# The first walk's rows kept in f32: one f32 matmul per tile in place of three bf16 ones on a split row

### What is the reference?

```python
out_deg = jnp.maximum(jax.ops.segment_sum(ones, s, num_segments=N), 1.0)
norm_src = (out_deg ** (-0.5))[:, None]
...
def _graph_conv(h, s, d, W, b, norm_src, norm_dst):
    h = h * norm_src
    m = jax.ops.segment_sum(h[s], d, num_segments=N)
    m = m * norm_dst
    return m @ W + b
...
h = _graph_conv(x, s, d, W1, b1, norm_src, norm_dst)
```

### What was edited?

`first_rows` stores the f32 rows straight from `sums_conv`: the table of the first walk has 512-byte f32 rows, the two buffers of split parts, the ScalarE copies and the two VectorE subtractions are gone, and the store of a segment waits for one VectorE multiplication. In the walk `conv1` alone, the gathered rows and the one-hot are f32, and one f32 matmul of 129 columns per tile takes the place of three bf16 matmuls of 128, 128 and 129 columns. The second walk keeps its split.

```diff
-        rows_conv = [nc.dram_tensor(f"rows_conv{i}", [NR, SPLIT * D], BF16).ap() for i in range(2)]
+        rows_conv = [nc.dram_tensor("rows_conv0", [NR, D], F32).ap(), nc.dram_tensor("rows_conv1", [NR, SPLIT * D], BF16).ap()]
...
-        split = SPLIT if kind == "conv" else 1
+        split = SPLIT if name == "conv2" else 1
...
-            of_rows = BF16 if kind == "conv" else F32
+            of_rows = BF16 if name == "conv2" else F32
...
-            part = [sb(f"first_part{g}", [P, SEG, SPLIT * D], BF16, scope) for g in range(2)]
-            left = [sb(f"first_left{g}", [P, SEG, D], F32, scope) for g in range(2)]
...
-                            act.copy(part[g][:, :, 0:D], sums_conv[:, here, 0:D]).then_inc(high_set.handle, 1)
...
-                            sp.dma_start(table[bass.ds((t * 2 + g) * SEG * P, SEG * P), :].rearrange("(b p) d -> p b d", p=P),
-                                         part[g][:, :, :]).then_inc(stored[g].handle, 16)
...
+                def body(t, first):
                     for g in range(2):
+                        here = bass.ds((t * 2 + g) * SEG, SEG)
+                        dve.tensor_tensor(sums_conv[:, here, 0:D], nodes[:, here, :], norm["src"][:, here].unsqueeze(2).to_broadcast([P, SEG, D]),
+                                          ALU.mult).then_inc(block_rows.handle, 1)
...
+                        sp.wait_ge(block_rows.handle, block_rows.at(t * 2 + g + 1))
+                        sp.dma_start(table[bass.ds((t * 2 + g) * SEG * P, SEG * P), :].rearrange("(b p) d -> p b d", p=P),
+                                     sums_conv[:, here, 0:D]).then_inc(stored[g].handle, 16)
...
-    walk("conv1", "dst", v["rows_conv"][0], SPLIT * D, "conv")
+    walk("conv1", "dst", v["rows_conv"][0], D, "conv")
```

More of the change, by code:

```diff
@@ L1570, in first_rows @@
         table = v["rows_conv"][0]
-        with ExitStack() as scope:
-            part = [sb(f"first_part{g}", [P, SEG, SPLIT * D], BF16, scope) for g in range(2)]
-            left = [sb(f"first_left{g}", [P, SEG, D], F32, scope) for g in range(2)]
[L1574 to L1609, removed]
-                            act.copy(part[g][:, :, 0:D], sums_conv[:, here, 0:D]).then_inc(high_set.handle, 1)
[L1611 to L1622, removed]
-                            sp.dma_start(table[bass.ds((t * 2 + g) * SEG * P, SEG * P), :].rearrange("(b p) d -> p b d", p=P),
-                                         part[g][:, :, :]).then_inc(stored[g].handle, 16)
-                    turns(sp, count, body)
-                    for g in range(2):
-                        sp.wait_ge(stored[g].handle, stored[g].at(16 * count))
@@ new lines, in first_rows, with _, body @@
+        with nc.Block() as block:
+            @block.vector
+            def _(dve):
+                dve.memset(sums_conv[:, :, D:], 1.0)
+                def body(t, first):
+                    for g in range(2):
+                        here = bass.ds((t * 2 + g) * SEG, SEG)
+                        dve.tensor_tensor(sums_conv[:, here, 0:D], nodes[:, here, :], norm["src"][:, here].unsqueeze(2).to_broadcast([P, SEG, D]),
+                                          ALU.mult).then_inc(block_rows.handle, 1)
+                turns(dve, count, body)
+            @block.sync
+            def _(sp):
+                def body(t, first):
+                    for g in range(2):
+                        here = bass.ds((t * 2 + g) * SEG, SEG)
+                        sp.wait_ge(block_rows.handle, block_rows.at(t * 2 + g + 1))
+                        sp.dma_start(table[bass.ds((t * 2 + g) * SEG * P, SEG * P), :].rearrange("(b p) d -> p b d", p=P),
+                                     sums_conv[:, here, 0:D]).then_inc(stored[g].handle, 16)
+                turns(sp, count, body)
+                for g in range(2):
+                    sp.wait_ge(stored[g].handle, stored[g].at(16 * count))
```

### What did one profiled run look like?

How to read it: one execution, slowest core, us unless ns; L and a number is a source line. 1 busy time by engine, 2 the same in 40 slices (tenths; PEclk the granted TensorE clock), 3 DMA queues, 4 the chain that set the end, 5 groups by cost and what they waited for, 6 DMA issues and landing times. The chain is left out here.

```text
span 13310.7 us, 290803 instructions
## 1 busy us (share of the span) xinstructions
PE 9935.7 (75%) x54305; PEld 6371.3 (48%) x54306; DVE 9002.8 (68%) x35800; ACT 4339.4 (33%) x15653; POOL 8536.2 (64%) x8833
## 2 busy tenths in 40 slices
PE   4645555558888898688888855777777588888887
PEld 4423333334444444444444424555555366666666
DVE  5566666666666666666666666777777677777777
ACT  0000000014444444333333312333333156666653
POOL 0067777766777777377777734777777177777750
PEclk9955555559999999799999976888988588888889
DMA  0133333322233233122222211222223234444430
GB/s 22 39 94 80 80 80 80 80 78 81 78 78 78 78 78 76 39 52 52 52 52 52 52 37 41 54 54 54 54 54 52 43 102 108 108 108 107 108 78 19
DMA packets 622431, 903.90 MB, mean 68 GB/s; under 512 B 309405, under 2 KB 448957, under 8 KB 622132
## 3 DMA queue, kind: packets, MB, share of 16 engines
q0 software_dynamic: 367040, 816.32, 24.5%
q1 hardware_dynamic: 255348, 87.11, 2.6%
HBM read 845.50 MB, written 59.83 MB: 68 GB/s over the span
## 5 line engine op out<-in xcount | busy, mean ns | idle before, releaser
L1397 DVE TENSOR_TENSOR sums<-sums,bank 128x128 f32 (+3 forms) x8800 | 2768.0, 315 | 2737.1 <-PE bank L1275 2505.4
L1184 POOL DMA_INDIRECT conv_got<-rows_conv,conv_record x3520 | 3398.2, 965 | 1285.7 <-issue 949.6
L1275 PE MATMUL bank<-conv_got,conv_hot 128*128 128x128 bf16 (+1 forms) x10560 | 1452.2, 261 | 995.2 <-issue 545.7
L1184 POOL DMA_INDIRECT cos_got<-rows_cos,cos_record x1760 | 1666.3, 947 | 813.6 <-issue 498.2
L1184 POOL DMA_INDIRECT msg_got<-rows_msg,msg_record x1760 | 1733.2, 985 | 672.4 <-issue 527.2
L1184 POOL DMA_INDIRECT gat_got<-rows_gat,gat_record x1760 | 1676.2, 952 | 543.0 <-issue 425.4
L1275 PEld LDWEIGHTS bank<-conv_got,conv_hot 128*128 128x128 bf16 x10560 | 770.5, 110 | 1823.3 <-issue 875.6
L1275 PE MATMUL bank<-gat_got,gat_hot 128*128 128x260 f32 x3520 | 1355.4, 472 | 37.5 <-DVE gat_got L1386 6.7
L1248 PE MATMUL bank<-sums,cos_hotT 128*128 x3520 | 948.6, 356 | 385.1 <-ACT cos_hotT L1438 268.6
L1275 PE MATMUL bank<-msg_got,msg_hot 128*128 128x128 f32 x3520 | 850.8, 324 | 303.5 <-DMA msg_got<-rows_msg,msg_record 223.7
L1460 ACT ACTIVATE gat_got<-gat_got 128x64 f32<-128x64 f32 x3520 | 1024.6, 341 | 0.0
(11 more groups left out here) (351 smaller groups left out, 20511.5 us busy)
## 6 DMA issues: line engine op xcount, KB each, us to landing
conv_got<-rows_conv,conv_record POOLq DMA_INDIRECT x3520
msg_got<-rows_msg,msg_record POOLq DMA_INDIRECT x1760
cos_got<-rows_cos,cos_record POOLq DMA_INDIRECT x1760
gat_got<-rows_gat,gat_record POOLq DMA_INDIRECT x1760
rows_gat<-gat_rows_rows SPq DMA_DIRECT2D x98, 130.0 KB, 2.0
rows_conv<-first_part SPq DMA_DIRECT2D x14, 672.0 KB, 4.4
conv_record<-records_dst SPq DMA_DIRECT2D x440, 16.0 KB
rows_cos<-cos_rows_rows SPq DMA_DIRECT2D x98, 65.0 KB, 1.9
```

Source lines behind the costliest of these rows:

```text
L1184: pool.indirect_dma_start(out=got[:, s, 0:width], out_offset=None, in_=rows, in_offset=bass.IndirectOffsetOnAxis(ap=record[s // HU][:, s % ...
L1275: ins = pe.matmul(bank[banks[s % len(banks)]][:, 0:right.shape[-1]], left, right, start=i == 0, stop=i == split - 1, skip_group_check=spli ...
L1397: dve.tensor_tensor(row, row, bank[banks[s % len(banks)]][:, 0:row.shape[-1]].unsqueeze(1), ALU.add).then_inc(added.handle, 1)
```

### How fast was the old version?

| | before |
|---|---|
| time, median of 3 runs | 13284.0 us (13280.8 to 13287.67) |
| the profiled execution's own time | 13312.84 us |
| its span | 13310.7 us |
| granted TensorE clock, mean | 0.835 |
| busy: TensorE, VectorE, GpSimd, ScalarE | 75%, 68%, 64%, 33% |

### What happened to the run time?

The kernel needs nearly the same time, 0.32% less.

The kernel after took 13239.83 us in the median (13238.52 to 13243.07), the kernel before 13280.86 us beside it: a ratio of 0.9968, with a 95% interval of 0.9958 to 0.9979, 41.0 us less. Both medians are of eight runs.

A forecast was written before the change was run, and what follows sets the result against it. GpSimd's gathers bound the walk, unchanged at 2200 us; the preparation, on the path with nothing overlapping it, falls from 68.6 to 32 us, 37 less: 13247 us, 13230 to 13264 in 8 of 10 cases.

The forecast's parts named there:

- the whole gain into writing the table: Preparation ahead of the first walk: 32 us in place of 68.6 from first multiplication to first gather, 37 us less.
- the copies and subtractions with their two buffers: Preparation before the change: this chain and the two part buffers hold back its 14 stores of 672 KB, within 68.6 us.
- The sum of the stage: Preparation after the change: 1 us to the first store, 25 of stores, 2 to land, 4 to first gather: 32 us.
- The 25 us: Stores of the preparation: 6.4 MB take as long as the load of x, some 24.7 us.
- The two small terms: End of the preparation: 2 us for the stores to land and 4 us from last landing to first gather.
- The walk stayed with GpSimd: First walk: bounded by gather issue on GpSimd, 1.25 us per tile, staying at 1760 x 1.25 = 2200 us.
- the smaller rows are worth nothing in the walk: First walk: 512-byte f32 rows are no cheaper to issue, 954 ns against 945, so fewer gathered bytes gain nothing.
- The step that failed: TensorE in the first walk: one f32 matmul, 0.29 us, takes about what three overlapped bf16 matmuls of 292 ns take.
- this idle time: TensorE in the first walk: idles beside GpSimd, 545.8 us of 1600 ahead of the tiles' first matmuls.
- The way to a slower kernel: TensorE in the walk: f32 load and matmul not overlapped, tile over 1.25 us; 0.05 more costs 88 us, 13335; slower 0.06.

### Why was the prediction right, and where steps of it were not?

**The main cause is the stage ahead of the walk.** The prediction put the whole gain into writing the table, with nothing from the walk: 13247 us, 37 us less. Measured were 13239.83 us, 41.0 us less, and in the traces the time from the first multiplication of that stage to the first gather fell from 68.57 to 28.12 us, by 40.45. The two halves of the change, run alone, settle it: with the new table and three bf16 matmuls (on the upper halves of the f32 words) the kernel took 13244.02 us, against 13285.37 before on that chip; with the old stage and the f32 matmul it took 13286.32. The stage and the 2.9 us of the walk below add up to 43.3 us in the traces, 2.3 more than the medians show; the eight runs of the kernel before lie up to 8.5 us apart.

**What the stage lost is a chain more than bytes.** The prediction named both, the copies and subtractions with their two buffers, and 9.6 MB of stores that became 6.4. With 14 stores of 448 KB in place of 672 behind the old chain of copies and subtractions the stage still took 61.40 us. So with the chain in place the bytes were worth 7.2 us, and leaving the chain and its buffers 33.3. How these divide between copies, subtractions and buffers was not shown. The stores of before kept the DMA engines busy for 0.45 of the stage, in bursts between which they waited for the next segment; after, they are the limit, at a share of 0.97. That rate, 283 GB/s, is for rows of 512 bytes; in a burst of before, rows of 768 bytes moved at 320 GB/s at a share of 1.02. The Trainium skill, "DMA: Bandwidth & Descriptors", section Specifications, gives 512 bytes as the least transfer for line rate. No run here wrote smaller rows, and in these traces the larger rows still moved faster.

**The sum of the stage was 4 us too long.** The forecast was 1 us to the first store, 25 for the stores, 2 to land and 4 to the first gather, 32 in all. The 25 us were taken from the load of the input x, the same bytes in the same rows, up to the operation that waited for it. They were right, but they held the landing already: from the first store to the first load of the walk, which waits for the last landing, it was 24.7 us, and from there to the first gather 2.3. The two small terms, 6 us, were 2.3.

**The walk stayed with GpSimd.** A gather takes 944 ns and the next follows 305 ns later, 1.25 us per tile, before and after. The prediction held that the smaller rows are worth nothing in the walk, which was nearly so: the 1760 gathers kept GpSimd busy for 1663.9 to 1664.0 us with rows of 768 bytes and for 1660.9 to 1661.7 with rows of 512, in all six traces, and the walk was 2.9 us shorter with the smaller rows, under bf16 and f32 matmuls alike.

**The step that failed: one f32 matmul costs about what three bf16 ones do.** The prediction counted 196 f32 matmuls in 57.8 us of another stage, 0.29 us each. They were 98 matmuls for 98 blocks, each recorded as two instructions, so 0.59 us each. The trace after bears it out: 2564 records for 1282 tiles. A tile after, from the first f32 weight load (PEld) to the start of the next small matmul:

```profile
1500.14 0.50 PEld L1275 LDWEIGHTS bank<-conv_got,conv_hot 128*128 128x128 f32 x2 [0.43 <-issue]
1500.74 0.29 PE L1215 MATMUL bank<-sums 128*128 128x98 bf16 x1
```

and one before:

```profile
1502.42 0.24 PEld L1275 LDWEIGHTS bank<-conv_got,conv_hot 128*128 128x128 bf16 x3 [0.88 <-issue]
1502.72 0.29 PE L1215 MATMUL bank<-sums 128*128 128x98 bf16 x1
```

The f32 matmul took 0.60 us, the three bf16 ones 0.30. TensorE's busy time in the walk rose from 1204 to 1617 us of some 2200. It cost nothing only because TensorE had that much idle time beside GpSimd: in 1600 us of the walk before, 545.8 us ahead of these matmuls, 0.43 us per tile where the f32 matmul added 0.30. The prediction had named this idle time; its price per matmul was half of the real one, and the room covered the error. The Trainium skill, "FP8 and Floating Point Precision", section TensorE Precision Notes, says that true FP32 takes four passes through the array. By that page an estimate for 129 columns at 1.2 GHz is 4 x 129 / 1.2 = 430 ns; the 0.60 us, and the 0.49 us of f32 matmuls that followed one another at the same clock, lie above it and hold weight loads too.

**The way to a slower kernel did not come.** It was that the weight load and the f32 matmul do not overlap at the low clock and TensorE passes 1.25 us per tile. Per tile it is taken for about 0.60 us by the f32 matmul and, by an estimate from their starts 0.08 us apart, less than 0.2 by the two small ones. When the f32 matmul was issued twice, the time was 13245.16 us, at a mean granted clock of 0.85 in the walk in place of 0.50. In a stretch of that walk at 0.50 (1.2 GHz), where TensorE worked without a gap, a tile with two f32 matmuls took 1.15 us, still less than 1.25. A whole walk of such tiles at the low clock was not run.

### What carries over to other kernels?

Before a change of a datatype is valued by the engine that computes with it, look at what prepares its operands: here the split took TensorE half the time of the f32 matmul (0.30 us per tile against 0.60) and cost 40 us ahead of the walk, in a stage where nothing else ran. In that stage, which does little but prepare and store, the DMA share of 0.45 was the sign that a chain or its buffers set the pace, and leaving them paid more than the bytes did (33.3 us against 7.2). When a duration per operation is taken from a group of records, divide by the operations that the program has (98 blocks), not by the records (196). And a cost on an engine off the path is first set against the idle time that it has there: 0.30 us more per tile on TensorE stayed within 0.43.

### What did the runs show of the hardware that was not expected?

- The granted clock rose with the work: in the same 2201 us of the walk it was 0.50 with one f32 matmul per tile (TensorE busy 1616.63 us) and 0.85 with two (1591.79 us), a mean over stretches at 0.50 (1171.48 to 1174.94 us) and at 1.00 (1150 to 1155 us). So the busy time of an engine off the path did not tell how much work it had.
- The record of the clock at the start of a trace doesn't tell the speed there. In the first 560 us it stands at 0.52 in the trace after and at 1.00 in that of before, and 1701 matmuls took 345.45 and 345.74 us. The mean clocks of the runs of the kernel after, 0.814 in three and 0.834 to 0.836 in five, go with no difference in time: 13238.52 to 13239.75 us and 13238.57 to 13243.07. The first 560 us of the two traces (columns as above), before and then after:

```profile
0.00:560.00 560.00, 345.74 (x1701) 289.44 (x1702) 325.14 (x709) 1.88 (x3) 5.20 (x14) 1.00 0.05 13
```

```profile
0.00:560.00 560.00, 345.45 (x1701) 289.17 (x1702) 326.05 (x713) 1.88 (x3) 5.20 (x14) 0.52 0.05 13
```
